# First normalisation of the third and later batches: from VectorE, first step of the next batch, to ScalarE, last step of the batch before

**Trace summary.** One profiled execution on the slowest core, in us unless ns is written; L12 is line 12 of the kernel. 1 busy time (PEld: TensorE's weight loads), 2 busy tenths in 40 slices (PEclk: granted clock), 3 DMA queues, 4 the chain that ended last, 5 costly groups with the idle time before them and its releaser, 6 DMA issues.

```text
span 354.7 us, 11028 instructions; the slowest of 8 cores (350.3 to 354.7 us)
## 1 busy us (share of the span) xinstructions
PE 340.6 (96%) x4575; PEld 323.9 (91%) x4575; DVE 241.8 (68%) x693; ACT 220.4 (62%) x582; POOL 182.0 (51%) x216
## 2 busy tenths in 40 slices
PE   7979999999999999999999999999999999999596
PEld 7969999899889989999999999999999999987485
DVE  3785867788679655886658656886566746596443
ACT  4754877768967376666747476665756667653230
POOL 2362565765497428373376526373375525755140
PEclk9996999999999999999999999999999999999789
DMA  7928420000001030001100030001000010000002
GB/s 171 285 55 256 130 62 2 0 4 4 2 2 31 2 121 2 2 3 61 61 2 3 2 120 3 2 2 62 3 0 4 3 61 2 3 0 33 30 36 82
DMA packets 10953, 15.12 MB, mean 43 GB/s; under 512 B 652, under 2 KB 5272, under 8 KB 10904
## 3 DMA queue, kind: packets, MB, share of 16 engines
q1 hardware_dynamic: 10744, 13.90, 12.9%
q0 software_dynamic: 160, 0.52, 0.6%
HBM read 10.23 MB, written 4.19 MB: 41 GB/s over the span
## 4 chain that ended last, share of the span: by engine, by line
PE 83%; DVE 5%; DMA 3%; SPq 3%; ACT 3%; issue 2%; POOL 1%; POOLq 0%; ACTq 0%
PE dense L853 34%; PE dense L797 24%; PE probT L976 8%; PE score L957 7%; PE probT L935 3%; DMA stage<-L_gnn_Wk 3%; PE dense L1108 2%; SPq L242 2%; PE score L1108 1%; PE score L913 1%; DVE pT_lo L550 1%; PE score L776 1%; PE dense L1125 1%; DVE hT_lo L550 1%; PE dense L868 1%
## 5 line engine op out<-in xcount | busy, mean ns | idle before, releaser
L369 POOL TENSOR_TENSOR prob<-prob,rtotal 128x512 f32<-128x512 f32 x64 | 65.8, 1042 | 68.0 <-DVE rtotal L619 68.0
L508 ACT ACTIVATE prob<-logit,low 128x256 f32<-128x256 f32 x128 | 64.2, 505 | 15.3 <-DVE low L671 15.3
L637 DVE SCALAR_TENSOR_TENSOR omain<-probT,bias_cols,orest 64x256 f32<-64x256 f32 x64 | 30.6, 478 | 52.7 <-ACT orest L452 51.6
L797 PE MATMUL dense<-hT_hi,wq_hi 64*128 64x256 f32 x208 | 61.2, 294 | 2.5 <-DVE qk L593 2.4
L797 PE MATMUL dense<-hT_hi,wk_hi 64*128 64x256 f32 x208 | 61.0, 293 | 0.0
L332 POOL TENSOR_TENSOR oT_lo<-omain,oT_hi 128x256 fp32r<-128x256 f32 x32 | 23.8, 744 | 68.9 <-ACT oT_hi L456 68.8
L797 PE MATMUL dense<-hT_hi,wq_lo 64*128 64x256 f32 x208 | 58.4, 281 | 0.0
L797 PE MATMUL dense<-hT_hi,wk_lo 64*128 64x256 f32 x208 | 58.3, 280 | 0.0
L797 PE MATMUL dense<-hT_lo,wk_hi 64*128 64x256 f32 x208 | 58.1, 279 | 0.0
L797 PE MATMUL dense<-hT_lo,wq_hi 64*128 64x256 f32 x208 | 58.1, 279 | 0.0
L671 DVE CUSTOM_DVE_ANT_0 logit<-score,mask 128x256 f32<-128x256 f32 x128 | 48.5, 417 | 3.8 <-PE score L957 3.8
(11 more groups left out here) (197 smaller groups left out, 1146.8 us busy)
## 6 DMA issues: line engine op xcount, KB each, us to landing
xr<-x SPq DMA_DIRECT2D x7, 512.0 KB, 3.8
out<-xr SPq DMA_DIRECT2D x7, 512.0 KB, 2.8
stage<-L_gnn_Wq SPq DMA_DIRECT2D x4, 256.0 KB, 6.6
stage<-L_gnn_Wk SPq DMA_DIRECT2D x4, 256.0 KB, 6.8
xr<-L_gnn_Wv SPq DMA_DIRECT2D x2, 512.0 KB, 7.7
stage<-L_gnn_Wo SPq DMA_DIRECT2D x4, 256.0 KB, 4.8
stage<-L_gnn_weight SPq DMA_DIRECT2D x4, 256.0 KB, 7.7
xr<-x SPq DMA_DIRECT2D x2, 256.0 KB, 3.3
```

Of the source, the lines that this page charges most:

```text
L369: pool.tensor_tensor(prob[:, e, :, :], prob[:, e, :, :], rtotal[:, e * NT:(e + 1) * NT].unsqueeze(2).to_broadcast((P, NT, N)), ALU.mult).t ...
L508: act.activation(prob[:, e, t, :], logit[:, e, t, :], ACT.Exp, bias=low[:, k:k + 1], scale=-1.0, accum_out=total[:, k:k + 1]).then_inc(exp ...
L637: dve.scalar_tensor_tensor(out=omain[own, :], in0=probT[e][0:HD, 0:N], scalar=bias_cols[own, 2 * DC + c:2 * DC + c + 1], in1=orest[own, :] ...
L797: mm = pe.matmul(accs[part][:, 0:N], (wq, wk)[part][s][own, k, cols(c)], hT_of(n // PAIRS)[m][own, k, :], start=(phase == 0 and k == 0 and ...
```

**Timings so far.**

| what | number |
|---|---|
| median of 3 runs | 353.69 us |
| the profiled execution: its own time, its span (core 3) | 356.45 us, 354.7 us |
| spans of the 8 cores | 350.3 to 354.7 us, granted clock 0.981 to 0.995 |
| busy: PE, DVE, ACT, POOL | 340.6, 241.8, 220.4, 182.0 us |
| share of PE in the chain that ended last | 83% |
| PE busy in 118 to 289 us of the span (four stretches) | 171.0 of 171 us |
| first normalisation on VectorE (L580, tile h) | 12 instructions, median 540 ns, from 61.1 to 254.1 us |
| its shifts on GpSimd for the second normalisation (L320) | 264 ns each |

**Reference program.**

```python
# x: (64, 256, 512) f32; adj: (256, 256) of 0 and 1; 8 heads of 64
h = relu(layernorm(x))                         # first normalisation, no scale and shift of its own
q, k, v = h @ Wq + bq, h @ Wk + bk, h @ Wv + bv
s = einsum('bqhd,bkhd->bhqk', q, k) / 8 + (1 - adj) * -1e9
x = x + (einsum('bhqk,bkhd->bqhd', softmax(s), v) @ Wo + bo)
h = relu(layernorm(x))                         # second normalisation
x = x + (einsum('nm,bmd->bnd', adj, h) @ weight + bias)
```

**Modification.** ScalarE computes h = rs * x + nm, with nm = -mean * rs; VectorE computed (x - mean) * rs. GpSimd makes the nm of the batches 2 and later with two more small instructions per batch in its step c = 2. ScalarE's instructions stand at the end of the step c = 3 of batch i, behind the high parts of q and k, for batch i+2; VectorE's stood at the end of the step c = 0 of batch i+1, for the same batch. Six batches (2 to 7) are concerned.

```diff
@@ gpsimd, step g
                 if c == 2 and i + 2 < NB:
                     scales(mv1, mv1_ready, ve1, var1_ready, rs1, rs1_ready, i + 2, range(NT))
+                    shifts(mv1, rs1, rs1_ready, nm1, nm1_ready, i + 2, range(NT))
@@ scalar
+            def input_normalised(n):
+
+                act.wait_ge(nm1_ready, 1 + n * NT)
+                for t in range(NT):
+                    act.activation(h[:, t, :], xr[:, n % RING, t, :], ACT.Identity, bias=nm1[:, t:t + 1],
+                                   scale=rs1[:, t:t + 1]).then_inc(h_ready, 1)
@@ scalar, step g
                 if g == 1:
-                    (the same instructions, written out for batch 1)
+                    input_normalised(1)
...
                 if c == 0 and i >= 2:
                     for t in range(NT):
                         h2_hi(i - 2, t)
+                if c == 3 and i + 2 < NB:
+                    input_normalised(i + 2)
                 if 1 <= g < 1 + DC:
                     weight_hi("wo", g - 1)
@@ vector, step g
                 if g + 2 <= LAST:
                     drain_both("qk", g + 2)
-                if c == 0 and 1 <= i and i + 1 < NB:
-                    normalise(h, xr[:, (i + 1) % RING, :, :], mv1, rs1, rs1_ready, h_ready, i + 1)
```

**Predicted.** TensorE was taken to bound the kernel, busy all the time from 118 to 289 us. Two stalls of 1.4 us on 353.7 us summed to 356.5 us; the prediction was 356.4 us, range 355.0 to 357.4 us.

**Effect.** Slower: a run takes 0.64% more time than it did.

| | before | after |
|---|---|---|
| median of 8 runs | 353.81 us (353.03 to 355.12) | 356.31 us (355.74 to 357.79) |
| ratio, 95% interval | | 1.0064 (1.0045 to 1.0083) |
| spans of the 8 cores, profiled execution | 350.3 to 354.7 us | 350.9 to 356.0 us |
| busy on the slowest core: PE, DVE, ACT, POOL | 340.6, 241.8, 220.4, 182.0 us | 340.7, 235.2, 228.4, 184.6 us |

A forecast was written before the change was run, and what follows sets the result against it.

The forecast's parts named there:

- what VectorE sheds buys nothing: Six batches: VectorE loses two 540 ns instructions per batch, gaining nothing, as TensorE is busy from 118 to 289 us.
- the pair of instructions fits into 2.88 us of idle time on ScalarE: Last four batches: ScalarE's added 1.5 us fits its idle time before pT_hi, read in step 16; cost nothing.
- the steps 4 and 8 have no slack: After the first two insertions: ScalarE paces, v, pT_hi, pT_lo and attention slip about 1.5 us; TensorE loses 1.4 us each.
- 1.5 us for the pair: ScalarE's two added instructions per batch, 0.81 us each, taken as about 1.5 us together because neighbours overlap a little.
- 0.1 us of slack at the attention: Steps 4 and 8: pT_lo ends at 56.80 and 89.72 us, the attention reading it starts at 56.90 and 89.80 us.
- VectorE's shorter end of the same steps: Rival, ends of steps 4 and 8: VectorE's removed pair lets next steps regain both stalls, 353.7 us; held unlikely.

**Why the prediction held, and where it was off.**

The main cause: the change made the kernel slower, 353.81 to 356.31 us, because in two steps, 4 and 8 (the first of the second and of the third batch), ScalarE now does two instructions of 0.8 us ahead of two others that TensorE needs: the drain of v (its copy out of PSUM) and the high part of the transposed softmax (pT_hi). There it has next to no idle time to take them, and TensorE, which bounds the kernel, waits. Each of the two steps grew by 1.25 us (7.98 to 9.24 us and 9.04 to 10.29 us), on every core, and no later step changed by more than 0.02 us. With batches 2 and 3 alone put back on VectorE the time was that of the kernel before (ratio 0.9985, 0.9955 to 1.0015), although GpSimd still did its new instructions for all six batches; with these two alone on ScalarE the whole loss was there (1.0073, 1.0041 to 1.0105).

- That what VectorE sheds buys nothing, because TensorE is always busy from 118 us on, held. Of VectorE's busy time 6.6 us went, and no step from 4 on became shorter by more than 0.02 us. The Trainium skill, Perfetto Trace Analysis, Optimization Strategies, says to "optimize those engines that are blocking the critical path to keep the matmul engine going". The trace agrees: from 45 to 300 us TensorE waited for VectorE before the change only twice for hT_lo (the low part of the transposed h) and once for omain (the attention's output), those waits stayed (0.8 and 0.7 us before, 0.9 and 0.7 us after), and the 6.6 us gained nothing.
- That in the four later batches the pair of instructions fits into 2.88 us of idle time on ScalarE held. In the first of them 1.51 us of idle time was left after the change, and with the pair done twice in every batch those steps still took 10.71 to 10.72 us.
- That the steps 4 and 8 have no slack, and that each delays the attention, held in place and in kind. The size was a little off: 1.4 us was forecast for each step, 1.25 us was measured. The forecast took 1.5 us for the pair and took off 0.1 us of slack at the attention. But the pair holds ScalarE for only 1.41 us (51.47 to 52.88 us). And before the change the drain of v did not start as soon as ScalarE was free: it started 0.66 us after the instruction ahead of it (wo_hi), in place of 0.52 us after the change. TensorE's last matmul of v had ended at 52.92 us, and the drain started at 52.99 us, so it had waited for that. These 0.14 us swallowed a part of the pair, and the drain moved by 1.27 us. Twice 1.25 us on top of 353.8 us is the measured 356.3 us. The forecast's sum, 353.7 + 2 * 1.4 = 356.5 us, is 0.2 us too high.
- The forecast named only the attention as the one that waits. TensorE stops earlier, at the product with Wo, which needs v's accumulators free (0.7 us of shift), and takes the rest at the attention. The sum is the same, since on VectorE the low part of the transposed softmax (pT_lo) stands behind that of v.
- That VectorE's shorter end of the same steps could give the loss back was held unlikely and did not happen: steps 5 and 9 took 8.52 and 8.34 us, before and after.

That it is the place and not the work was shown by moving the two early pairs to the end of the steps 4 and 8, behind those drains: both steps took 7.98 and 9.04 us again, with ScalarE's work unchanged. The loss did not vanish, part of it moved: 0.70 us in step 5 and a net 0.90 us in the steps 9 and 10, together 1.6 us of the 2.5 us, ratio 1.0043 (1.0023 to 1.0063).

**What to carry to other kernels.**

An engine with 38% idle time can still be the one that paces a step: before work is moved to it, look at the instruction that follows the new place in every kind of step, the irregular first ones above all, and see whether a wait stands in front of it. Work that goes into a wait is free until the wait is used up (2.82 us into 2.86 us cost nothing); where there is none, nearly all of it is paid (1.25 of 1.41 us here), once per place. Where cores differ by more than the effect, compare the lengths of steps between two marks on the bounding engine, which here agreed within 0.06 us from step 4 on while the spans differed by 5 us.

**What the runs showed of the hardware.**

- TensorE's clock did not suffer from the short waits of the changed kernel (0.5 and 0.2 us; granted 1.00 on all eight cores from 45 to 300 us). With the pair doubled, behind a wait of 2.0 us that all eight cores had, it was granted 0.50 (1.2 GHz) on four of them in step 4: rows of matmuls of 64x512 took 0.63 us in place of 0.39 to 0.41 us, and the step 1.0 us more than on the other four. Behind the second such wait, in step 8, it fell on seven of the eight. What picks the cores was not found. The Trainium skill, TensorE: Matmul & The Clock Gate, Part 1, has 1.2 GHz as the level of an idle array that activity lifts to 2.4 GHz; the rows agree with the two levels.
- The same normalisation of one 128x512 tile took 0.81 us on ScalarE and 0.54 us on VectorE. On VectorE one of the twelve took 0.96 us, at 61 us, while GpSimd was working; GpSimd's two instructions there took 0.95 and 1.47 us in place of 0.74 and 1.29 us. That the two engines disturb each other was not tried.
